# Unread TensorE products between the real ones in the routing and retention output stages

**Profiler page.** The page is one execution under the profiler, slowest core; times in us unless marked ns, Lnnn a source line. Parts: engine busy times, 40 slices in busy tenths (PEclk is TensorE's granted clock), DMA queues, the critical chain, the costliest instruction groups (busy, mean ns, idle before and its releaser), DMA issues. The chain is left out here.

```text
span 6998.2 us, 191756 instructions
## 1 busy us (share of the span) xinstructions
PE 6015.1 (86%) x69323; PEld 3315.7 (47%) x69323; DVE 4847.7 (69%) x8357; ACT 3252.6 (46%) x5508; POOL 2296.7 (33%) x2566
## 2 busy tenths in 40 slices
PE   6799999999966783899999824988799999999977
PEld 4233333333335551566666613755455555555546
DVE  6799999999924102656565560117699999999976
ACT  2188888888831340434344201214444444444432
POOL 0011111111110001000000013013499999999951
PEclk8699999999987885999999757999899999999976
DMA  4311111111134215010100223227511111111133
GB/s 135 89 29 30 36 29 32 34 29 35 28 85 118 69 47 155 11 32 1 32 22 1 74 78 87 60 59 231 156 37 37 37 38 37 36 37 37 37 82 96
DMA packets 395668, 408.53 MB, mean 58 GB/s; under 512 B 53218, under 2 KB 371146, under 8 KB 389932
## 3 DMA queue, kind: packets, MB, share of 16 engines
q1 hardware_dynamic: 339627, 332.69, 17.1%
q0 software_dynamic: 35904, 48.45, 2.7%
q10 hardware_dynamic: 19712, 21.53, 0.9%
HBM read 232.39 MB, written 170.09 MB: 58 GB/s over the span
## 5 line engine op out<-in xcount | busy, mean ns | idle before, releaser
L2724 POOL TENSOR_TENSOR retention_decayed<-retention_third,retention_decay_table 128x384 f32<-128x384 f32 x1728 | 1690.2, 1005 | 111.6 <-ACT retention_third L2746 107.2
L2705 DVE TENSOR_TENSOR retention_decayed<-retention_scores,retention_decay_table 128x768 f32<-128x768 f32 x1728 | 1654.0, 957 | 95.0 <-PE retention_scores L2666 62.3
L745 DVE TENSOR_REDUCE softmax_part_max<-softmax_ring 128x1 f32<-128x512 f32 (+1 forms) x2880 | 1609.4, 628 | 64.5 <-PE softmax_ring L644 62.4
L778 ACT ACTIVATE softmax_probs<-softmax_scores 128x768 f32<-128x768 f32 x1728 | 1401.9, 811 | 254.4 <-PE softmax_scores L668 163.7
L2746 ACT COPY retention_third<-retention_scores 128x384 f32<-128x384 f32 x1728 | 826.7, 478 | 896.3 <-PE retention_scores L2666 896.3
L2666 PE MATMUL retention_scores<-retention_q_half,retention_k_piece 96*32 96x384 bf16 x20736 | 1185.2, 325 | 36.6 <-DMA retention_v_piece<-ret_v 29.8
L2678 PE MATMUL retention_sums<-retention_decayed,retention_v_piece 128*32 128x288 f32 x13824 | 1183.1, 407 | 6.7 <-POOL retention_decayed L2724 0.6
L679 PE MATMUL softmax_sums<-softmax_probs,softmax_v_piece 128*32 128x192 f32 x13824 | 923.1, 339 | 20.8 <-ACT softmax_result L758 20.7
L644 PE MATMUL softmax_ring<-softmax_k_next,softmax_q_next 60*128 60x512 f16 (+1 forms) x2880 | 881.4, 370 | 32.1 <-DMA softmax_k_next<-rope_k 27.6
L2666 PEld LDWEIGHTS retention_scores<-retention_q_half,retention_k_piece 96*32 96x32 bf16 x20736 | 628.4, 95 | 518.4 <-DVE retention_decayed L2705 42.2
L668 PE MATMUL softmax_scores<-softmax_q_third,softmax_k_piece 63*128 63x384 bf16 x3456 | 858.9, 329 | 9.0 <-issue 6.8
(11 more groups left out here) (385 smaller groups left out, 7606.8 us busy)
## 6 DMA issues: line engine op xcount, KB each, us to landing
ret_v<-ret_proj_values SPq DMA_DIRECT2D x8, 1728.0 KB, 8.9
retention_v_piece<-ret_v SPq DMA_DIRECT2D x144, 96.0 KB
ret_q<-ret_proj_parts SPq DMA_DIRECT2D x48, 216.0 KB, 2.8
ret_k<-ret_proj_parts SPq DMA_DIRECT2D x48, 216.0 KB, 3.0
retention_q_half<-ret_q SPq DMA_DIRECT2D x96, 108.0 KB
retention_k_piece<-ret_k SPq DMA_DIRECT2D x144, 72.0 KB
rope_v<-rope_values SPq DMA_DIRECT2D x8, 1152.0 KB, 5.7
softmax_v_piece<-rope_v SPq DMA_DIRECT2D x96, 96.0 KB
```

The lines of the kernel that those rows point to most:

```text
L745: nc.vector.reduce_max(part_max[h % 2][:, j, c:c + 1], ring[m % DEEP][:, 0:CHUNKS[c][1]], axis=X)\
L778: nc.scalar.activation(probs[step % 4][:, :].rearrange("p (c q) -> p c q", c=2), scores[n % 2][:, :, 0:QC], ACT.Exp, scale=scale).then_inc ...
L2705: nc.vector.tensor_tensor(weights[n % 4][:, 0:2 * QC].rearrange("p (c q) -> p c q", c=2), scores[n % 2][:, 0:2, 0:QC], table[:, table_at(n ...
L2724: nc.gpsimd.tensor_tensor(weights[n % 4][:, 2 * QC:HALF], third[n % 3][:, :], table[:, at:at + QC], ALU.mult)\
```

**Starting point.**

| | before |
|---|---|
| median of 3 runs | 6995.63 us (6991.1 to 7012.61) |
| profiled execution, time / span | 6999.69 us / 6998.2 us |
| TensorE products busy | 6015.1 us, 86% |
| VectorE busy | 4847.7 us, 69% |
| ScalarE busy | 3252.6 us, 46% |
| GpSimd busy | 2296.7 us, 33% |
| mean granted TensorE clock | 0.908 of full |
| routing, first to last logit product | 3950.0 to 4059.1 us, 24 chunks |
| retention output, first to last sign product | 6772.4 to 6992.7 us, 32 chunks |

**Task.**

```python
t = t + _L2_ffn_ref(_ln_t(t), ...)   # probs = softmax(xf @ switch_w + switch_b); argmax, ranks, scatter
t = t + _L3_attn_ref(_ln_t(t), ...)  # out = retention + k; out normalised per head over (s, d)
t = t + _L3_ffn_ref(_ln_t(t), ...)   # x @ sign(weight).T
```

**Change tried.** In each of the two chunk loops, TensorE gets `fill(n)`: n float32 products of the 128 x 128 identity with itself, each into the same 128 columns of a PSUM bank. In routing the bank is `column`, which is used only after the loop; three products stand before a chunk's waits and three after its logits. In the retention output the bank is the new `unread`; four stand before the waits and four after the products. Nothing waits on them and nothing reads them.

```diff
@@ -2179,9 +2179,15 @@
             pe.wait_ge(norm.ones_row, 2)
             pe.wait_ge(ones_set, 1)
 
+            def fill(n):
+
+                for _ in range(n):
+                    nc.tensor.matmul(column[:, 0, 0:P], identity[:, :], identity[:, :], start=True, stop=True)
+
             def body(b, c, left):
                 k = b * CH + c
                 xn = norm.xn[c % 2]
+                fill(3)
                 pe.wait_ge(norm.tr_free, 2 * k + 2)
                 pe.wait_ge(logits_copied, k)
                 for t in range(TPC):
@@ -2792,6 +2799,7 @@
         bank = [ps(f"bank{i}", [P, 512], F32) for i in range(2)]
         product = ps("product", [P, 4, 256], F32)
         grouped = ps("grouped", [P, 512], F32)
+        unread = ps("unread", [P, 512], F32)
         consts_in, signed = sem("consts_in"), sem("signed")
         rows_in = [sem(f"rows_in{i}") for i in range(2)]
         tokens_in, stored = ([sem(f"{n}{i}") for i in range(4)] for n in ("tokens_in", "stored"))
@@ -2894,9 +2902,15 @@
                                                    identity[0:HC, 0:HC])
                     last.then_inc(rows_turned, 1)
 
+            def fill(n):
+
+                for _ in range(n):
+                    nc.tensor.matmul(unread[:, 0:P], identity[:, :], identity[:, :], start=True, stop=True)
+
             def body(b, c, left):
                 rh, j = divmod(c, 4)
                 m, k = b * 2 + rh, b * 8 + c
+                fill(4)
                 pe.wait_ge(norm.tr_free, 2 * k + 2)
 
                 pe.wait_ge(added, k)
```

**After the run.** The edit hardly moved the run time (-0.34%).

| | before | changed |
|---|---|---|
| median, 10 runs each | 7003.51 us | 6979.66 us |
| ratio, 95% interval | | 0.9966 (0.9958 to 0.9974) |
| profiled execution, time / span | 6999.69 / 6998.2 us | 6972.1 / 6970.6 us |
| routing, first to last logit product | 109.1 us | 86.0 us |
| retention output, first to last sign product | 220.3 us | 220.4 us |

The whole gain, 0.34% or 24 us, is as large as what the routing stage alone became shorter by (23.1 us). The retention output has the higher clock and takes as long as before. (The two profiled spans differ by 27.6 us; the rest of that, 4.5 us, lies in stages that the change doesn't touch.)

A forecast was written before the change was run, and what follows sets the result against it. The prediction took a slow TensorE to bind routing, and in the retention output TensorE with VectorE close behind. From 6995.6 us it took 6 us off routing and 15 us off the retention output: 6975 us, range 6940 to 7045 us.

The forecast's parts named there:

- routing was bound by a slow TensorE: Routing: TensorE, 87% busy at clock 0.50 with VectorE 58% busy, was taken to bind the loop.
- routing's gain: Routing, 24 chunks: 4.3 us a chunk instead of 4.55 us, so 6 us less.
- one chunk in five: Routing: clock high in four chunks of five, about 3.7 us each; otherwise 6.8 us a chunk at the low clock.
- the way to slower: Routing: 8-column products count for little, clock stays 0.50, 54 us added, total 7035 us; slower by over 0.3%: chance 0.28.
- the retention output, forecast 15 us: Retention output, eight half images: 27.6 us each becomes 25.7 us, fillers mostly in gaps, so 15 us less.
- the one wait: Retention output: the uncovered 4.50 us idle stretch drops the clock once per half image, one slow chunk, about 2.7 us more.
- the pace of 23 us: Retention output: at full clock VectorE and its drains set about 5.7 us a chunk, 23 us a half image.
- the idle stretch: Retention output: head statistics leave TensorE idle for 4.50 us in each half image, not covered by the change; the clock falls there.

**Why the prediction came out right in the sum and wrong in both terms.**

The change made the kernel 0.34% faster (0.9966, 0.9958 to 0.9974), 24 us, and the forecast was 21 us. That the two are so close is luck: the forecast gave routing 6 us and the retention output 15, and they gave 23 and 0. **The main cause is TensorE's clock in routing**: fillers of 128 columns between the real products took it from 0.50 to 1.00, and the stage from 109.1 to 86.0 us. With the fillers in routing alone the ratio was 0.9970 (0.9957 to 0.9984); with those in the retention output alone it was 1.0005 (0.9995 to 1.0015).

**Right: routing was bound by a slow TensorE.** At 87% busy and a clock of 0.50, with VectorE at 58%, the chunk (384 tokens, one pass of the loop) shortened from 4.6 to 3.55 us with the clock. The forecast had 3.7 us for it at the full clock, with all six fillers added to TensorE's work; three of them ran inside the 0.85 us of ScalarE's copies.

**Mis-sized: routing's gain, forecast 6 us, measured 23 us.** The step was the assumption that one chunk in five would run at the low clock with its fillers (6.8 us), 4.3 us on average. Only the first did: the clock rose some 9 us after TensorE's first record of the stage and was 1.00 to the end of the loop, and the average was 3.6 us (86.0 / 24). The forecast gave no reason for the one in five; the rows that it had showed a changing clock in the other stage, with its wait of 4.5 us, and routing has no such wait.

**Not met, but not far off: the way to slower.** The forecast named a clock that stays at 0.50 in routing. The fillers of the change didn't meet it; others did. With fillers of 8 columns, TensorE was busy without a gap, the clock stayed at 0.50, and routing took 146.4 us, 37 us more than before. With three fillers of 128 columns a chunk instead of six it stood at 0.50 for the first 43 us in one trace, at 100% busy. The Trainium skill, "TensorE: Matmul & The Clock Gate", section "What's actually happening", says that the clock is low unless activity releases it, and names two levels; the trace agrees on the levels (0.50 and 1.00). The busy share of the profile did not tell which of them stood: at 100% busy it was 0.50 with fillers of 8 columns and 1.00 with six of 128.

**Wrong: the retention output, forecast 15 us, measured 0** (220.3 and 220.4 us), with the clock at 0.86 instead of 0.67. The forecast said that the eight fillers of a chunk mostly fit in gaps and that VectorE would set the pace, at 5.7 us a chunk or 23 us a half image (four chunks), plus 2.7 us for the one wait. The chain of waits, followed back from the end, says otherwise. Per half image the products gave back 6.5 us of the chain (14.3 to 7.8), and the fillers took 6.6 us of it. Some of them stood in the worst place, behind a wait of 4.5 us in which the clock had fallen: eight records took 2.05 us with the products queued behind them. That the stage came out even is a balance: of the last five half images four grew, by 0.4 to 1.9 us, and one fell from 34.5 to 29.7 us, in which VectorE had been held 4.7 us before. Leaving out the fillers behind the wait alone shortened the stage by 4.2 us in its trace; the ratio of the whole kernel didn't show it (0.9968 against 0.9966). Even with that wait filled and GpSimd's sum left out a half image took 24.4 us, so the pace of 23 us was never reached.

**Missed: GpSimd's sum.** The forecast has no term for it. Its 5.07 us hold up two of VectorE's float32 operations in SBUF, the variance and the normalisation: each one that began during the sum ended when the sum did. Before, this cost 7.4 us in the stage (2.7 and 4.7 us over the 5.0 and 29.6 us that the two took with the sum reduced to two columns); after, the variance alone lost 13.9 us, since it now fell 2.3 to 2.8 us into each of the six sums. With the sum reduced to 2 of 2304 columns, in a kernel whose idle stretch was filled, the stage fell from 200.5 to 186.7 us. The Trainium skill, "SBUF — State Buffer", section "SBUF: two separate sides", says that VectorE and GpSimd share a pair of ports as an exclusive lock held for a whole instruction, by VectorE operations with two inputs in SBUF or in a mode that uses both ports. The trace agrees: the variance that began 2.43 us into the sum ended at its end, while VectorE's statistics and its additions out of PSUM ran beside it with their usual times. No row names the mode in which the variance ran, so that it was this lock is inferred from the times.

**Forecast and true, but not used: the idle stretch.** The 4.50 us before the head statistics were left empty by the change, and behind them TensorE was at the low clock once per half image, as forecast. With 16 fillers there, and none right behind, the stage took 200.5 us and the ratio was 0.9951 (0.9932 to 0.9969). With that, half the fillers in routing and GpSimd's sum in six pieces, it was 0.9902 (0.9885 to 0.9920).

**Fallen on the way:** a thought that came after the forecast, that the transfer of the rows and keys which GpSimd adds was part of the loop. With the keys loaded earlier and no fillers the sum began earlier, the whole became slower (1.0028, 1.0018 to 1.0037), and the stage took 235.1 us instead of 220.3: VectorE's variance lost 19.1 us instead of 2.7, and TensorE waited 4.33 us for what stood behind it.

Open: what decides when the clock rises if there are only three fillers a chunk (9 to 43 us after the first records of the stage, by run), and how the loss in the retention output divides between fillers and holding up, since each moves the other; no run kept the fillers of the change and left out the sum. The runs with the sum reduced, with the sum in pieces (first trace), with fillers only in the idle stretch, and of routing with three fillers or narrow ones are single ones.

**What to carry to other kernels.**

Fillers paid here where the loop was bound by TensorE at the low clock and they stood inside waits that were there anyway. Put them ahead of a wait, not between a long wait and the product that follows it, and read from the chain of waits how much of them is on it. Read the granted clock and not the busy share to see whether they work: here it rose with fillers of 128 columns and stayed at 0.50 with fillers of 8, at 100% busy. Where an engine becomes faster and the stage does not, look for operations whose duration has changed though their shape has not, and for whoever ends at the same moment.

**What the runs showed of the hardware that was not expected.**

- TensorE can be busy 30.00 of 30 us at a clock of 0.50, for 146 us, with products of 8 columns between transposes.
- With three 128-column fillers ahead of a chunk's waits the clock of routing rose between 9 and 43 us after TensorE's first records there, in five traces of the same instructions in this stage; with six fillers after some 9 us in four traces.
- A float32 operation of 96 x 3 elements on VectorE, 0.17 us alone, took 1.0 to 3.9 us when it began during GpSimd's 96 x 2304 sum, the longer the earlier it began: in eleven traces it ended within 0.05 us of the sum's end each time. Six sums of 384 columns took 5.81 us in all instead of 5.07 and held up the next operations in line instead.
